# Chunked state-space scan: order of the work at batch boundaries and before the first batch

**Trace summary.** How to read it: one execution, slowest core, us unless ns; L and a number is a source line. 1 busy time by engine, 2 the same in 40 slices (tenths; PEclk the granted TensorE clock), 3 DMA queues, 4 the chain that set the end, 5 groups by cost and what they waited for, 6 DMA issues and landing times. The chain is left out here.

```text
span 810.2 us, 10784 instructions; the slowest of 8 cores (804.0 to 810.2 us)
## 1 busy us (share of the span) xinstructions
PE 637.5 (79%) x3585; PEld 379.0 (47%) x3585; DVE 536.9 (66%) x1478; ACT 355.9 (44%) x590; POOL 221.9 (27%) x289
## 2 busy tenths in 40 slices
PE   0899686999999996999798787998495525577975
PEld 0786373444444443687686452222253312343443
DVE  4566854888878888443596668882676767557623
ACT  1354436766657663333454332267231243132551
POOL 0300222454455553354652151000011302200000
PEclk9999857999999997999899795699697656578998
DMA  8200000000000000000300000100000000002000
GB/s 256 72 1 1 0 27 1 1 2 1 1 1 1 2 1 2 1 1 1 104 1 1 1 1 29 41 1 1 1 1 0 1 0 0 0 8 63 2 1 14
DMA packets 5727, 13.06 MB, mean 16 GB/s; under 512 B 1352, under 2 KB 4264, under 8 KB 5288
## 3 DMA queue, kind: packets, MB, share of 16 engines
q1 hardware_dynamic: 5240, 9.38, 3.7%
q10 hardware_dynamic: 432, 2.99, 1.4%
HBM read 9.25 MB, written 0.26 MB: 12 GB/s over the span
## 5 line engine op out<-in xcount | busy, mean ns | idle before, releaser
L1623 DVE TENSOR_REDUCE a_mx<-PS 128x1 f32<-128x512 f32 (+3 forms) x128 | 67.8, 583 | 20.3 <-PE PS L1453 12.2
L1563 ACT ACTIVATE a_Pb<-PS 128x1024 f32<-128x1024 f32 (+3 forms) x64 | 52.9, 866 | 58.9 <-PE PS L1488 30.2
L1874 PE MATMUL PS<-XT,W 128*128 128x512 f32 (+1 forms) x112 | 63.6, 682 | 0.0
L458 ACT ACTIVATE r_gates<-PS,W 128x256 f32<-128x256 f32 x96 | 41.0, 475 | 46.1 <-PE PS L415 43.9
L409 PE MATMUL PS<-XT,W 128*128 128x256 f32 x192 | 49.4, 395 | 1.3 <-DMA own_slot<-own 1.3
L1451 PE MATMUL PS<-Ks,Qs 128*128 128x512 bf16 (+3 forms) x128 | 46.1, 410 | 4.5 <-DVE a_mx L1623 1.9
L415 PE MATMUL PS<-r_c,W 128*128 128x256 f32 x192 | 47.5, 384 | 0.0
L2212 DVE SCALAR_TENSOR_TENSOR XN<-XN,ms_bct 128x1024 f32<-128x1024 f32 x32 | 41.3, 1291 | 3.6
L409 PEld LDWEIGHTS PS<-XT,W 128*128 128x128 f32 x192 | 37.9, 199 | 7.3 <-DMA own_slot<-own 1.7
L1486 PE MATMUL PS<-Qs,Ks 128*128 128x512 bf16 (+3 forms) x128 | 36.3, 362 | 5.7 <-DMA Qs<-a_mT 5.4
L2025 ACT ACTIVATE XN<-PS 128x1024 f32<-128x1024 f32 x32 | 33.0, 1031 | 15.7 <-PE PS L1905 15.6
(11 more groups left out here) (405 smaller groups left out, 1576.4 us busy)
## 6 DMA issues: line engine op xcount, KB each, us to landing
W<-w ACTq DMA_DIRECT2D x1, 1900.0 KB, 17.6
W<-w SPq DMA_DIRECT2D x1, 1900.0 KB, 21.7
WE<-e SPq DMA_DIRECT2D x1, 1536.0 KB, 8.0
X<-x SPq DMA_DIRECT2D x2, 512.0 KB, 8.6
X<-x ACTq DMA_DIRECT2D x2, 512.0 KB, 9.1
Qs<-a_qparts SPq DMA_DIRECT2D x12, 80.0 KB
Ks<-a_kparts SPq DMA_DIRECT2D x12, 80.0 KB
r_w_raw<-q SPq DMA_DIRECT2D x1, 560.0 KB, 7.6
```

Of the source, the lines that this page charges most:

```text
L458: act.activation(gates[:, h_, k, :], banks[3 * h_ + k][:, 0:HALF], fn, bias=w(b)).then_inc(gate_ready, 1)
L1563: act.activation(Pb[:, kt % 2, 2 * pair:2 * pair + 2, q0:N], PS[:, 2 * pair:2 * pair + 2, q0:N], ACT.Exp).then_inc(exped, 1)
L1623: take(kind, n, lambda bank: dve.tensor_reduce(mx[:, g % 2, qt * JH + j:qt * JH + j + 1], bank[:, 0:cols], AX_X, ALU.max))
L1874: pe.matmul(banks[6 + (7 * v + k) % 2][0:rows, :], env["W"][:, a:a + rows], XT[:, bass.ds(b * N, N)], start=True, stop=True).then_inc(p1_f ...
```

**Timings so far.**

- median of 3 runs: 813.54 us
- profiled execution, its own time: 812.03 us
- span of its slowest core: 810.2 us
- PE / DVE / ACT / POOL busy: 79% / 66% / 44% / 27%
- turning, rates and softplus ahead of the first batch: from 97 to about 137 us of the span
- scan of the 8 batches: from about 137 to 320 us
- from one batch to the next (first SiLU of z0 to the same of the next): 160.83 to 183.35 us, 22.5 us
- granted TensorE clock, 96.0 to 113.9 us: 0.60
- granted TensorE clock, 113.9 to 137.0 us: 0.70
- granted TensorE clock, 160.0 to 205.0 us: 1.00

**Reference program.**

```python
zxbcdt = u @ W_in.T
z0 = zxbcdt[..., :D_INNER]
x0 = zxbcdt[..., D_INNER:2 * D_INNER]
xBC = zxbcdt[..., 3 * D_INNER:3 * D_INNER + D_XBC]
dt = jax.nn.softplus(zxbcdt[..., -NHEADS:] + dt_bias)
A = -jnp.exp(A_log)
xBC = _silu(causal_conv4(xBC, conv_w) + conv_b)        # 4 taps over time
x, Bm, Cm = split(xBC)
def step(h, inp):
    x_t, B_t, C_t, dt_t = inp
    dA = jnp.exp(dt_t * A)[:, :, None, None]
    h = dA * h + dt_t[:, :, None, None] * x_t[..., None] * B_t[:, None, None, :]
    return (h, jnp.einsum('bhpn,bn->bhp', h, C_t) + D_param[None, :, None] * x_t)
y = scan(step)
y = _layernorm(y) * ln_gamma + ln_beta
gate = jax.nn.sigmoid(y @ W_gate.T + b_gate)
return jnp.concatenate([_silu(z0) * x0, gate * y], axis=-1) @ W_out.T
```

**Modification.** Item 1 takes over from item 2 the three scaled copies and GpSimd's adds (`SPREAD`), so these now come in chunks 0 to 2, and item 2 gets VectorE's taps. The first z0 projection moves from chunk 3 to chunk 2. At the end of a batch the exponential of the next batch's chunk 0 stands behind the SiLUs and the copy, VectorE makes the two gate products (`gated`) ahead of `mix`, and in chunk 3 `finish` stands ahead of the last tap. Ahead of the first batch the projections, taps, SiLUs and gates of batch 0 are made between the turned rows, ahead of the softplus, in banks 4 to 7.

```diff
@@ -1735,9 +1735,9 @@
         spare = env["XN"][:, :, :].rearrange("p t d -> p (t d)")
-        sel32 = spare[:, 0:MH * P]
-        shifted = [sel32[:, 0:N], sel32[:, N:2 * N], sb("shifted", [P, N])[:, :]]
+        sel32 = spare[:, 2 * MH * P:3 * MH * P]
+        shifted = [spare[:, 0:N], spare[:, N:2 * N], sb("shifted", [P, N])[:, :]]
         Eb = spare[:, MH * P:3 * MH * P].rearrange("p (u h t) -> p u h t", u=2, h=MH)
@@ -1790,11 +1790,19 @@
-        PROJECTED = [(0, 1), (2,), (), (3, 4)]
+        PROJECTED = [(0, 1), (2,), (3,), (4,)]
...
-        TAPPED = [((0, 1), (0, 2), (0, 3)), ((1, 1), (1, 2)), ((1, 3),), ()]
+        SPREAD = 1
+        TAPPED = [((0, 1), (0, 2), (0, 3)), ((2, 1), (2, 2)), (), ((2, 3),)]
+        EARLY_ROWS = {3: 2, 4: 3, 6: 4}
+        def bank_of(b, k):
+            if b == 0:
+                return banks[(6, 5, 7, 4, 6, 7, 6)[k]]
+            return banks[6 + (7 * (b % 2) + k) % 2]
@@ -1807,7 +1815,7 @@
-            sp.wait_ge(x_turned, G)
+            sp.wait_ge(x_turned, 6)
             sp.dma_start(sel32[:, :], env["s_in"]).then_inc(slanded, 16)
@@ -1835,14 +1843,19 @@
                         raw_rates(g - FIRST_ROWS)
+                    if g in EARLY_ROWS:
+                        project(0, 0, EARLY_ROWS[g])
                 for g in range(G - FIRST_ROWS, G):
...
                 mm.then_inc(raw, 1)
+                project(0, 0, 5)
+                project(0, 0, 6)
...
                 pe.matmul(banks[1][:, 0:NT * MH], w("tri"), flat(ra), start=True, stop=True).then_inc(cum_sums, 1)
+                pe.wait_ge(p1_act, 4)
                 pe.matmul(banks[4][:, 0:NT * MH], w("ones"), flat(ra), start=True, stop=True).then_inc(cum_sums, 1)
@@ -1865,13 +1878,21 @@
                 name, m, rows = ITEMS[k]
-                if k < 4:
-                    if b or k >= 2:
-                        pe.wait_ge(p1_dve, b * 4 - 1 + k)
+                if b == 0:
+                    if k in (4, 5):
+                        pe.wait_ge(p1_dve, k - 3)
+                    elif k == 6:
+                        pe.wait_ge(p1_act, 5)
+                elif k < 3:
+                    pe.wait_ge(p1_dve, b * 4 - 1 + k)
+                elif k == 3:
+                    pe.wait_ge(p1_act, b * 5 + SPREAD + 1)
+                elif k == 4:
+                    pe.wait_ge(p1_dve, b * 4 + 2)
                 else:
...
                 a = WL[name][0] + m * P
-                pe.matmul(banks[6 + (7 * v + k) % 2][0:rows, :], env["W"][:, a:a + rows], XT[:, bass.ds(b * N, N)],
+                pe.matmul(bank_of(b, k)[0:rows, :], env["W"][:, a:a + rows], XT[:, bass.ds(b * N, N)],
                           start=True, stop=True).then_inc(p1_full, 1)
@@ -1946,13 +1967,14 @@
                         chunk_back(b, u, c)
-                    if proj and (scan or c):
+                    if proj and scan:
                         for k in PROJECTED[c]:
...
                     chunk_front(b + 1, v, 0)
-                    project(b + 1, v, 5)
-                    project(b + 1, v, 6)
+                    if scan:
+                        project(b + 1, v, 5)
+                        project(b + 1, v, 6)
@@ -1969,6 +1991,13 @@
                         first_tap(0, 0, PROJECTED[0][g - FIRST_ROWS])
+                    if g == 4:
+                        first_tap(0, 0, 2)
+                    if g == 5:
+                        small_inputs(0)
+                wide_input(0, 0)
+                wide_input(0, 1)
+                gates(0)
                 act.wait_ge(steps, 3)
@@ -1981,8 +2010,6 @@
-                act.wait_ge(prep, 2)
@@ -1996,17 +2023,37 @@
                 tap = lambda j: w("convw", rows)[:, i * DCONV + 3 - j:i * DCONV + 4 - j]
-                bank = banks[6 + (7 * v + k) % 2][0:rows, :]
+                bank = bank_of(b, k)[0:rows, :]
                 if b:
...
                 first = act.activation(acc[0:rows, i, :], bank, ACT.Identity, bias=w("convb", rows)[:, i:i + 1], scale=tap(0))
-                if k < 2:
+                if k != SPREAD:
                     first.then_inc(p1_act, 1)
...
+            def small_inputs(n):
+                act.wait_ge(taps, n * 6 + 3)
+                act.activation(BT[:, n % 2, :], acc[0:16, 2, :], ACT.Silu).then_inc(conv_ready, 1)
+                act.activation(CT[:, n % 2, :], acc[32:48, 2, :], ACT.Silu).then_inc(conv_ready, 1)
+            def wide_input(n, m):
+                if m == 0:
+                    act.wait_ge(pool_taps, n * 3 + 3)
+                else:
+                    act.wait_ge(taps, n * 6 + 6)
+                act.activation(xc[:, n % 2, m, :], acc[:, m, :], ACT.Silu).then_inc(conv_ready, 1)
+            def gates(n):
+                for m in range(2):
+                    k = 3 + m
+                    act.wait_ge(p1_full, n * 7 + k + 1)
+                    if n:
+                        act.wait_ge(mlp_ready, n * 2 + m - 1)
+                    act.activation(sz[:, m, :], bank_of(n, k), ACT.Silu).then_inc(p1_act, 1)
@@ -2033,29 +2080,24 @@
                         chunk_inputs(ci)
-                    if scan and c < TPG - 1 or proj and c == TPG - 1:
+                    if scan and c < TPG - 1:
                         chunk_decay(ci)
-                    if proj and c < 2 and (scan or c):
+                    if proj and scan and c < 2:
                         for k in PROJECTED[c]:
...
                 if proj:
+                    if not scan:
+                        chunk_decay(0)
                     if scan:
...
                         act.wait_ge(y_used, b * 4 + 2)
-                    act.wait_ge(taps, n * 6 + 3)
-                    act.activation(BT[:, v, :], acc[0:16, 2, :], ACT.Silu).then_inc(conv_ready, 1)
-                    act.activation(CT[:, v, :], acc[32:48, 2, :], ACT.Silu).then_inc(conv_ready, 1)
-                    act.wait_ge(taps, n * 6 + 6)
-                    act.activation(xc[:, v, 0, :], acc[:, 0, :], ACT.Silu).then_inc(conv_ready, 1)
-                    act.wait_ge(pool_taps, n * 3 + 3)
-                    act.activation(xc[:, v, 1, :], acc[:, 1, :], ACT.Silu).then_inc(conv_ready, 1)
-                    for m in range(2):
-                        k = 3 + m
-                        act.wait_ge(p1_full, n * 7 + k + 1)
-                        if scan:
-                            act.wait_ge(mlp_ready, b * 2 + m + 1)
-                        act.activation(sz[:, m, :], banks[6 + (7 * v + k) % 2], ACT.Silu).then_inc(p1_act, 1)
+                        small_inputs(n)
+                        wide_input(n, 0)
+                        wide_input(n, 1)
+                        gates(n)
                     chunk_inputs(n * 4)
+                    if scan:
+                        chunk_decay(n * 4)
@@ -2084,10 +2126,10 @@
             def later_tap(n, j):
-                pool.wait_ge(p1_act, n * 5 + 3)
+                pool.wait_ge(p1_act, n * 5 + SPREAD + 1)
                 if j > 1:
                     pool.wait_ge(pool_taps, n * 3 + j - 1)
-                pool.tensor_tensor(acc[:, 1, j:N], acc[:, 1, j:N], shifted[j - 1][:, 0:N - j], ALU.add).then_inc(pool_taps, 1)
+                pool.tensor_tensor(acc[:, 0, j:N], acc[:, 0, j:N], shifted[j - 1][:, 0:N - j], ALU.add).then_inc(pool_taps, 1)
@@ -2106,7 +2148,7 @@
                     if proj:
-                        for j in ((), (1,), (2, 3), ())[c]:
+                        for j in ((), (1, 2), (3,), ())[c]:
                             later_tap(b + 1, j)
@@ -2136,7 +2178,7 @@
                 dve.memset(cs, 0.0).then_inc(cs_cleared, 1)
-                for k, j in TAPPED[0] + TAPPED[1] + TAPPED[2]:
+                for k, j in TAPPED[0] + TAPPED[1] + TAPPED[3]:
                     other_tap(0, 0, k, j)
@@ -2182,16 +2224,16 @@
                 i = (k - 1) % 3
-                bank = banks[6 + (7 * v + k) % 2]
+                bank = bank_of(b, k)
                 if j == 1:
...
                 else:
-                    dve.wait_ge(taps, b * 6 + 3 * k + j - 1)
+                    dve.wait_ge(taps, b * 6 + 3 * (k // 2) + j - 1)
                 dve.scalar_tensor_tensor(acc[0:rows, i, j:N], bank[0:rows, 0:N - j],
...
                 if j == DCONV - 1:
-                    dve.wait_ge(taps, b * 6 + 3 * k + 3)
+                    dve.wait_ge(taps, b * 6 + 3 * (k // 2) + 3)
                     dve.sem_inc(p1_dve, 1)
@@ -2258,6 +2300,15 @@
+            def gated(n):
+                for m in range(2):
+                    k = 5 + m
+                    dve.wait_ge(p1_full, n * 7 + k + 1)
+                    dve.wait_ge(p1_act, n * 5 + 4 + m)
+                    dve.tensor_tensor(mlp[:, m, n, :], sz[:, m, :], bank_of(n, k), ALU.mult).then_inc(mlp_ready, 1)
+                    dve.wait_ge(mlp_ready, n * 2 + m + 1)
+                    dve.sem_inc(p1_dve, 1)
@@ -2266,6 +2317,9 @@
                         finish(last)
+                    if proj and scan and c == TPG - 1:
+                        for k, j in TAPPED[c]:
```

(12 more changed lines are left out.)

**Outcome.** The edit saved 0.68% of the run time.

The kernel after the change takes 808.74 us (median) against 813.97 us before, 12 runs each: a ratio of 0.9932, 95% interval 0.9920 to 0.9944, so 5.2 us or 0.68% faster. The profiled executions are 808.75 us (span of the slowest core 806.9 us) and 812.03 us (810.2 us). Of the experiments, the first four ran on a chip on which the kernel before took 837.0 us with wide swings in stages that the edits don't touch; their whole times say little, and they are read by the lengths of stretches in their traces.

What follows compares the result with a forecast made beforehand. VectorE was taken to set the scan's pace, idling only around batch boundaries and before the first batch, so only these could give time: 813.5 - 3.5 - 2.9 = 807 us, range 801.5 to 812.5.

Steps and rivals of the forecast that it cites:

- the gain ahead of the first batch: Before batch 0: SiLUs and projections leave the path, three projections come ahead of the raw rates' end; net 2.9 us less.
- The seven batches: At the seven batch boundaries: about 0.5 us less each, 3.5 us in all; VectorE's work elsewhere unchanged.
- the SiLUs and two projections that no longer stand behind the softplus: Before batch 0: SiLUs holding the turning of chunk 0, 4.7 us gone; two last projections ahead of chunk 1, 3.68 us gone.
- The second term: Before batch 0: three projections ahead of the raw rates' end on a gapless, low-clock TensorE, 3 x 1.84 = 5.5 us more.
- The change at the boundary: Each boundary: 0.8 us counted on from earlier SiLUs; gate products fill the 2.3 us load and exponential; net 0.5 us less.
- the strongest way to the other side: Exponential holds VectorE, +1.0 us at seven boundaries; ScalarE eats the first part's gain: about 820 us; over 0.5% slower 0.13.
- The step that failed: In the scan from chunk 1 to chunk 3: VectorE hardly idles, and moving taps between chunks leaves its work unchanged.

Runs made afterwards that it cites:

- the first four: Kernel after with first part put back, 845.43 us; that plus three unused products, 845.22; boundary order put back, 851.46; GpSimd's first add held back, 835.55.

**Why the prediction was right, by two sizes that missed in opposite directions.**

**Outcome.** 807 us was forecast, 808.74 us measured, inside the range of 801.5 to 812.5; 6.4 us faster was the sum, 5.2 us was measured. The sign and the place of the gain ahead of the first batch were right. The seven batches have the wrong sign: 3.5 us less was forecast for them, and they take 3.5 us more on the median core and 4.0 us more on core 3, which was the slowest before. That the whole came within 2 us of the forecast is luck: the part ahead of the first batch gave 5 us more than forecast on that core, and the batches 7.5 us less.

**The main cause.** The gain is the part ahead of the first batch. On core 3 it takes 39.1 us in place of 47.0 (8.0 us less), on the median core 38.8 in place of 44.7. With that part alone changed the kernel took 811.14 us against 815.11 us; with that part alone put back, the rest changed, its median core took 41.9 us in it and its slowest 46.4, against 38.8 and 39.1 with the new order. On core 3 the seven batches then take 163.5 us in place of 159.5 and give 4.0 us back.

**The forecast for the first part was 2.9 us, too small.** It had two terms. The first is the SiLUs and two projections that no longer stand behind the softplus: 8.4 us less was forecast. From the first exponential of the scan to the first state copy it measured 11.6 to 4.3 us on core 3, 7.3 us less. Against that stands a term that the forecast put at nothing: from the end of the raw rates to that exponential it takes 15.6 us in place of 13.5 on core 3. 1.7 us of this are 32 small products that turn the cumulative rates; they take 3.65 us at a granted clock of 0.50 where core 3 had 1.99 at 1.00. With the new first part they took 3.65 us on all eight cores, in every such kernel traced; with the old one 1.99 on six. The old order had two projections shortly ahead of them, which the new one has made earlier; that this is the reason is argued from the order and not shown by a run.

The second term is the three projections moved ahead of the end of the raw rates: 5.5 us more was forecast, as 3 x 1.84 us at the low clock. That is the mis-sized term on the core that counts. On core 3 the raw rates end 2.7 us earlier, as the last 24 products take 2.74 us where core 3 had 5.13 us, and on the median core 1.4 us later. Three unused products put in the same places of the old first part made its raw rates end 3.05 us later on the median core, 1.0 us each, about what one takes at the high clock (1.10 us). The whole of that first part then took 4.8 us more on the median core, near the forecast, but 0.4 us more on the slowest (46.8 against 46.4 us), and the slowest core sets the time. I had read the clock from one core's rows as if it held for all cores and for the kernel with more work in it. The Trainium skill, page "TensorE: Matmul & The Clock Gate", section "What's actually happening", says that the clock follows how busy TensorE has been; the rows agree, since with the early products, used or unused, the last 24 took 2.74 us on all eight cores.

**The change at the boundary was nearly right.** 0.5 us was forecast for each, 0.78 us measured between the last skip product (D times x, added to y) of a batch and the next state copy (6.32 to 5.54 us). The two gate products cover the table load and the exponential as said: the products end at 179.91 and the exponential at 179.93 us. An exponential behind the SiLUs that holds VectorE up was also the strongest way to the other side, and it didn't come. With the exponential put back ahead of the SiLUs, and the z0 projection left in chunk 2 where the change has it, the boundary took 6.77 us where the clock stayed high, and the seven batches took 16 to 26 us longer, since at 39 of 56 boundaries the clock fell: in one such batch ScalarE waited 3.99 us for the differences of the cumulative rates, TensorE's matmuls stood for 1.68 us behind it, and the granted clock over the next 10 us was 0.71.

**The step that failed** is the sentence that moving taps between chunks leaves VectorE's work as it was. The counts stay, the times don't: the scaled copies come a chunk earlier, so GpSimd's first add starts together with VectorE's mask product and the second while it runs, and the mask product takes 2.30 us in place of 1.23; the next takes 1.97 in place of 1.46. That is 1.6 us a batch, so a batch grows from 22.53 to 23.25 us in spite of the better boundary. With the first add held back until the mask product is done, and nothing else, the mask product took 1.23 us, a batch 22.35 us, and the kernel 801.84 us against 815.11 us. The seven batches then took 156.1 us against 159.5 before, 3.4 us less. That this is the size of the forecast (3.5 us) is chance: the boundary took 6.29 us there, as in the kernel before, since the last x input waited 2.22 us for GpSimd's third add. One core of the kernel before had no batch at the low clock, and its seven batches took 157.7 us: about 1.6 us of the 3.4 is the order of the work, and the rest that no batch ran at the low clock.

The Trainium skill, page "GPSIMD Engine Reference", section "Key points", says that GpSimd shares its SBUF interfaces with VectorE and contends with VectorE instructions that have two SBUF inputs. The trace agrees: the mask product has both inputs in SBUF and slows, and the taps, with one input in PSUM, take 1.52 us beside an add and 1.53 us without.

**What stays open.** How the 5.2 us divide between the first part and the loss of low-clock batches isn't settled by whole times: the kernel with the first part alone has a ratio of 0.9958 (0.9938 to 0.9979), the whole change 0.9932 (0.9920 to 0.9944), and over these stretches their slowest cores both take 219.6 us. Nor do the traces hold all of the 5.2 us: the two profiled executions differ by 3.3 us (812.03 to 808.75 us), as that of the kernel before was 1.9 us faster than its median, and core 3's stretches by 4.0 us (223.6 to 219.6). Why the first part runs at the low clock on some cores and not on others of the same execution is open too.

**What to carry to other kernels.**

When work moves in time on an engine that is off the critical path, look at what it will then run beside: here VectorE's product of two inputs in SBUF and GpSimd's adds slowed each other, and one wait that keeps them apart was worth more (6.9 us) than the whole change (5.2 us). Work without need of the slow chain (here the softplus) belongs ahead of it. Price it at the clock that TensorE has with that work in place, on all cores, and by what it does to the slowest of them; then look at what it leaves behind, as here 32 products took 3.65 us in place of 1.99. When a run gives back just what was forecast, read the stretch that should have given it: here the boundary hadn't. Two moves that depend on one another, as a projection brought forward and an exponential put back, are to be tried together.

**What the runs showed of the hardware that was not expected.**

- The same first part takes 40.7 to 47.0 us on the eight cores of one execution of the kernel before; in the same trace of before the last 24 raw-rate products take 2.74 us on two cores, 3.1 us on two and 5.1 us on four. The granted clock is not the same on all cores.
- A mask product of 128x1024 float32 takes 1.23 us alone and 2.30 us beside two adds of 128x511 and 128x510, and these 3.28 us in place of 2.50. The add that started first kept its time (1.25 us); the mask product and the second add (1.89 us in place of 1.09) were held up.
- A table load takes 1.28 us, and the exponential starts 0.01 us behind its end (177.62 + 1.28 = 178.90, 178.91).
- Seven of the 56 batch-to-batch steps of the kernel before (eight cores, seven each) ran 1.7 to 1.9 us longer, as in the one shown two projections took 3.67 us at a granted clock of 0.50 where they mostly take 1.98 us. TensorE's longest stand at these boundaries is 1.15 us. With a stand of 0.21 us (the kernel after) none of 56 was hit, with 1.7 us 39 were.
